# Matmul operands moved to one byte residue modulo 512 in the on-chip memory of each partition

## The edit

No instruction, size, queue or wait is touched; only the addresses of tiles are. In `Common` the identity goes behind the small tiles, and the `scale` and `bvs` tiles join them; in the window and the feed-forward phase the small tiles go behind the large ones; the stack from the top moves down by 96 bytes.

```diff
 class Common:
-        self.ident = mem.sb("ident", [P, P])
         self.half = mem.sb("half", [P, 1])
         self.eps = mem.sb("eps", [P, 1])
+        self.scale = mem.sb("scale", [P, 32])
+        self.bvs = mem.sb("bvs", [P, C])
+        self.ident = mem.sb("ident", [P, P])
...
 # window_attention: sq, xn, hf, hh, hl, qk, rot, qkr, v, qkt, pr, prt, oh, ol, ... now follow each other
         sq = m.sb("sq", [P, D])
-        ss = m.sb("ss", [P, 2])
-        var = m.sb("var", [P, 2])
-        rstd = m.sb("rstd", [P, 2])
         xn = m.sb("xn", [P, 2, D])
...
-        negmax = m.sb("negmax", [P, H])
         pr = m.sb("pr", [P, H, P])
-        sums = m.sb("sums", [P, H])
-        rsum = m.sb("rsum", [P, H])
         prt = m.sb("prt", [P, H, P])
...
         turned = m.sb("turned", [TURNED_ROWS, P])
+        ones = m.sb("ones", [P, P])
+        rows_buf = m.sb("rows", [1, 6, D])
         sig = m.sb("sig", [P, C])
         silu = m.sb("silu", [P, C])
-        ones = m.sb("ones", [P, P])
-        rows_buf = m.sb("rows", [1, 6, D])
+        (ss, var, rstd, negmax, sums, rsum follow here)
...
 # feed_forward: ss, st, mv, var, rstd go from ahead of xn to behind xo
...
 class Early:
+    LINE_UP = 96
     def __init__(self, nc, mem, T):
-        end = nc.sbuf_top // 64 * 64
+        end = nc.sbuf_top // 64 * 64 - self.LINE_UP
...
 # build
-        scale, bvs = base.sb("scale", [P, 32]), base.sb("bvs", [P, C])
-        small = (base.sb("m16", [P, 16]), base.sb("nmh", [16, 2, P], F32R), base.sb("nml", [16, 2, P], F32R))
+        scale, bvs = common.scale, common.bvs
+        negmax = (base.sb("nmh", [16, 2, P], F32R), base.sb("nml", [16, 2, P], F32R))
+        small = (base.sb("m16", [P, 16]), *negmax)
```

More of the change, by code:

```diff
@@ L204, in window_attention @@
         turned = m.sb("turned", [TURNED_ROWS, P])
-        sig = m.sb("sig", [P, C])
-        silu = m.sb("silu", [P, C])
         ones = m.sb("ones", [P, P])
@@ L210, in window_attention @@
         rows_buf = m.sb("rows", [1, 6, D])
+        sig = m.sb("sig", [P, C])
+        silu = m.sb("silu", [P, C])
+        ss = m.sb("ss", [P, 2])
+        var = m.sb("var", [P, 2])
+        rstd = m.sb("rstd", [P, 2])
+        negmax = m.sb("negmax", [P, H])
+        sums = m.sb("sums", [P, H])
+        rsum = m.sb("rsum", [P, H])
         row = {name: rows_buf[:, n] for n, name in enumerate(("g1", "b_ff2", "bg", "ln_g", "ln_b", "bb"))}
@@ L797, in feed_forward @@
         xw = m.sb("xw", [P, 2, D])
+        xn = m.sb("xn", [P, 2, D])
+        hf = m.sb("hf", [P, 2, C, P])
+        xres = m.sb("xres", [P, K, D])
+        xo = m.sb("xo", [P, K, D])
         ss = m.sb("ss", [P, 2])
@@ L802, in feed_forward @@
         rstd = m.sb("rstd", [P, 2])
[L803 to L806, removed]
         psum = common.psum
```

## The program it belongs to

```python
# layer 0, on x [2, 2048, 512]: window attention (128 rows, 8 heads of 64) and a feed-forward
x = _rmsnorm(group_x, scale1) * (1 + sc_msa) + sh_msa
q, k, v = split(x.reshape(B * nw, 128, D) @ W_qkv + b_qkv, 3); q, k = _rope(q), _rope(k)
x = res + g_msa * (softmax(q k^T / 8) v @ W_out + b_out)
h = gelu((_rmsnorm(x, scale2) * (1 + sc_mlp) + sh_mlp) @ W_ff1 + b_ff1)   # 512 -> 2048
x = x + g_mlp * (h @ W_ff2 + b_ff2)                                        # 2048 -> 512
# layer 1: full attention over 2048 rows, 16 heads of 32, then a conditioned layer norm
qkv = _sln(x, cond) @ Wqkv.T + bqkv
out = (softmax(q k^T) / D ** 0.5) v @ Wp.T + bp
h1 = out + x
return _sln(h1, cond) + h1
```

## Where the time went without the edit

| what | before |
|---|---|
| times, all runs | 1023.99 and 1039.89 us (median 1031.94) |
| the profiled execution's own time | 1022.77 us |
| its span in the trace (slowest core) | 1020.7 us |
| spans of the 8 cores | 1015.1 to 1020.7 us |
| mean granted TensorE clock, by core | 0.995 to 0.998 |
| PE busy, share of the span | 981.3 us, 96% |
| PEld (weight loads, beside PE) | 713.3 us, 70% |
| DVE / ACT / POOL busy | 642.2 / 423.9 / 283.1 us |
| chain that ended last: PE / DVE / DMA | 83% / 8% / 3% |

### One profiled run, no edit

The page is one execution under the profiler, slowest core; times in us unless marked ns, Lnnn a source line. Parts: engine busy times, 40 slices in busy tenths (PEclk is TensorE's granted clock), DMA queues, the critical chain, the costliest instruction groups (busy, mean ns, idle before and its releaser), DMA issues.

```text
span 1020.7 us, 13313 instructions; the slowest of 8 cores (1015.1 to 1020.7 us)
## 1 busy us (share of the span) xinstructions
PE 981.3 (96%) x5001; PEld 713.3 (70%) x5001; DVE 642.2 (63%) x945; ACT 423.9 (42%) x1003; POOL 283.1 (28%) x208
## 2 busy tenths in 40 slices
PE   3999999999999999999999999999999999999998
PEld 2567777877877887888788788887778644444343
DVE  2888878688764554242334435447889867576795
ACT  2454444555553431221212123234532466666674
POOL 0011010122111132020202201132330398998601
PEclk9999999999999999999999999999999999999998
DMA  8903111421116501100110141088787506110101
GB/s 266 265 13 133 33 62 39 141 63 63 52 63 166 185 11 52 52 22 1 52 62 11 49 138 42 20 153 191 148 157 168 103 1 128 30 42 1 53 1 42
DMA packets 44106, 83.44 MB, mean 82 GB/s; under 512 B 4330, under 2 KB 4798, under 8 KB 43843
## 3 DMA queue, kind: packets, MB, share of 16 engines
q1 hardware_dynamic: 41924, 78.48, 28.3%
q10 hardware_dynamic: 2118, 4.11, 2.0%
HBM read 58.84 MB, written 15.80 MB: 73 GB/s over the span
## 4 chain that ended last, share of the span: by engine, by line
PE 83%; DVE 8%; DMA 3%; issue 2%; ACT 2%; SPq 1%; DVEq 0%; ACTq 0%
PE psum L72 18%; PE psum L74 18%; PE psum L73 17%; PE psum L1682 7%; PE psum L1123 6%; PE psum L1703 6%; PE psum L1687 2%; DMA all_kst<-qkv_fl 2%; PE psum L714 2%; PE psum L752 2%; PE psum L697 2%; PE psum L678 1%; DMA l_rows_raw<-in_w_ada 1%; PE psum L731 1%; DVE win_pr L595 1%
## 5 line engine op out<-in xcount | busy, mean ns | idle before, releaser
L1142 DVE TENSOR_REDUCE all_mx<-psum 128x1 f32<-128x512 f32 x256 | 161.6, 684 | 50.8 <-PE psum L1123 50.1
L1616 ACT ACTIVATE l_prob<-psum 128x512 f32<-128x512 f32 x256 | 130.9, 613 | 59.3 <-PE psum L1682 58.9
L918 ACT ACTIVATE ff_g<-psum,l_cols 128x512 f32<-128x512 f32 x64 | 44.0, 689 | 247.5 <-PE psum L74 247.5
L954 DVE CAST ff_gh<-ff_g 128x512 fp32r<-128x512 f32 x64 | 34.8, 543 | 173.2 <-ACT ff_g L918 170.8
L1595 POOL TENSOR_TENSOR l_acc<-l_acc,l_prob 128x2048 f32<-128x2048 f32 x27 | 126.4, 4680 | 7.6 <-ACT l_prob L1616 4.1
L72 PE MATMUL psum<-l_rows_hi,l_w_lo 128*128 128x512 f32 x208 | 82.7, 397 | 0.7 <-DVE l_w_lo L144 0.7
L74 PE MATMUL psum<-l_rows_hi,l_w_hi 128*128 128x512 f32 x208 | 81.3, 391 | 0.0
L73 PE MATMUL psum<-l_rows_lo,l_w_hi 128*128 128x512 f32 x208 | 81.3, 391 | 0.0
L1123 PE MATMUL psum<-all_kst,all_qst 96*128 96x512 f32 x192 | 74.5, 406 | 1.7 <-DVE all_mx L1142 0.9
L72 PE MATMUL psum<-ff_w_hi,ff_gl 128*128 128x512 f32 x192 | 75.7, 394 | 0.0
L74 PE MATMUL psum<-ff_w_hi,ff_gh 128*128 128x512 f32 x192 | 74.9, 390 | 0.0
(11 more groups left out here) (229 smaller groups left out, 2074.9 us busy)
## 6 DMA issues: line engine op xcount, KB each, us to landing
ff_w_raw<-in_w_ff SPq DMA_DIRECT2D x5, 1024.0 KB, 17.7
win_xw<-in_x SPq DMA_DIRECT2D x16, 256.0 KB, 3.1
win_xres<-in_x SPq DMA_DIRECT2D x16, 256.0 KB, 2.9
x<-win_xo SPq DMA_DIRECT2D x16, 256.0 KB, 2.0
ff_xw<-x SPq DMA_DIRECT2D x16, 256.0 KB, 2.6
ff_xres<-x SPq DMA_DIRECT2D x16, 256.0 KB, 4.7
x<-ff_xo SPq DMA_DIRECT2D x16, 256.0 KB, 2.0
qkv_xw<-x SPq DMA_DIRECT2D x16, 256.0 KB, 6.3
```

The costliest lines, as they stand in the source:

```text
L918: act.activation(g[:, c_ % 2], ps_f[c_ % 2], ACT.Gelu_apprx_tanh, bias=cols[:, COL["b_ff1"] + c_:COL["b_ff1"] + c_ + 1]).then_inc(gelu_don ...
L954: dve.tensor_copy(gh[:, p], g[:, p]).then_inc(gh_done, 1)
L1142: dve.tensor_reduce(self.mx[:, p, col:col + 1], self.bank(at), AX.X, ALU.max).then_inc(self.done, 1)
L1616: act.activation(prob[:, kt % RING, h], ps_st[:, count(item, U, HG * kt + h) % BANKS, :], ACT.Exp).then_inc(exp_done, 1)
```

## Timing with the edit

Change in run time: -0.3%.

| | before | after |
|---|---|---|
| median time | 1023.61 us (16 runs) | 1020.30 us (17 runs) |
| ratio, from undisturbed runs | | 0.997, 95% interval 0.9958 to 0.9982 |
| time of the profiled execution, its span | 1022.77, 1020.7 us | 1020.11, 1018.1 us |
| spans of the 8 cores | 1015.1 to 1020.7 us | 1012.9 to 1018.1 us |
| PE busy, slowest core | 981.3 us | 977.9 us |

The change makes the kernel faster by 0.3%: small, but clear of its interval, and within 2%. The instructions are the same 13,313 and stand in the same order; no group of DVE, ACT or POOL changed by more than 0.6 us over the whole span, in the mean of the cores. (Some executions of either kernel run at a visibly lower clock on one die; they are left out of the ratio.)

The account below looks back on a forecast made before the run. The prediction took TensorE to bound the kernel in every phase. From 1023 to 1024 us it took off 2.5 us, a tenth of 25 us, and nothing for DVE and ACT, giving 1021 us, in a range of 1006 to 1032.

Parts of the forecast that it names:

- TensorE to bound the kernel in every phase: Whole kernel: TensorE is busy for 981.3 of 1020.7 us, so the change acts only through matmul or landing times.
- counted nothing for DVE: Whole kernel: DVE and ACT tiles move too but stand off the path nearly everywhere, so no gain was counted.
- a floor of 391 ns per matmul: Feed-forward and layer 1 projections: both operands at residue 352, 391 ns per 512-column matmul, taken as the aligned floor.
- 25 us: Everything above the floor: 4.3 us window projections, 6.9 us scores, some 14 us sister groups; 2.5% of the time.
- a tenth of it: Share of the 25 us above the floor that the prediction counted as gain: 2.5 us.
- the window phase's output product: Window phase: moving operand at 32, weights at 352, yet 391 ns; taken as a reason to expect little gain.
- the mean of 427 ns: Full attention's scores: median 402 ns, mean pulled up by single ones up to 792 ns, seen as restarts after waits.
- way to slower: Full attention's first scores: 24 key landings taking half as long again would add about 15 us, to 1038 us.
- the likeliest case: Whole kernel: a change within 2%, chance 0.83, against 0.12 for faster and 0.05 for slower by over 2%.

## Afterwards

### Why the prediction was right in its sum, and wrong in its account

The main cause of the measured outcome: the change took some 5.7 ns off the pace of the 540 window projection matmuls of each core (234.1 to 228.4 ns from start to start, 3.1 us), because their stationary operands no longer stand 96 bytes beside the residue of the weights streamed meanwhile; about half of it went into longer waits for DVE. Moving those two tiles alone, with everything else as before, gave that pace and a ratio to the kernel before of 0.9983 (0.9974 to 0.9992), where the full change has 0.997 (0.9958 to 0.9982). Putting them alone back in the kernel after gave 234.7 ns.

- The prediction took TensorE to bound the kernel in every phase. That was too broad. In the window phase (36 to 303 us, core 2) DVE was busy for 215 us beside PE's 261, and PE's wait for the normalised probabilities grew from 4.1 to 5.6 us in the mean of the cores. It counted nothing for DVE, which was right as to DVE's own operations, of which no group changed by over 0.2 us, but wrong as to the path: DVE decided how much of PE's gain arrived.
- It put all that stood above a floor of 391 ns per matmul at 25 us, and counted on a tenth of it. The step that failed is the test for what an address can take. Of the first group of the window projections' matmuls, 30 of 180 per core took over 420 ns (mostly 480 to 500), nearly all of them the first behind a transpose or a score; they account for 17 of the 22 ns by which the group's mean over all cores stood above 391 ns, in both kernels alike. The whole group gave 5 ns; its two sisters, which stood only 6 to 7 ns above the floor on the slowest core, gave as much. By the summed matmul times, the three groups gave 1.0, 1.0 and 0.9 us in the mean of the cores. A look at medians (398 ns, where an aligned group had 389) would have shown the part that an address can take. The tenth itself was a guess that came out near: 2.5 us forecast, 3.3 us measured between the medians.
- It argued that the window phase's output product, with its stationary operand at 32 and its weights at 352, runs at the floor in spite of the widest gap, so that a mismatch costs little. The rows were read rightly and the inference was wrong, since the cost doesn't grow with the distance, which is 192 bytes there when counted modulo 512. With the weights at 352, the projections' own operands gave a pace of 233.1 ns at a distance of 32 bytes, 234.2 at 96, 232.5 at 128, and 229.3 at 192, 228.5 at 256, 228.4 at 0. The output product stood at 192 and had nothing to gain: 229.6 ns before, 230.2 after.
- It put the mean of 427 ns of the full attention's later scores down to restarts and not to an address. The second half is borne out: keys and queries moved, and the mean is 427 ns after too.
- Its way to slower was that the keys' landings (transfers) would take half as long again at their new address. They didn't. The two groups, which took 7.8 and 9.5 us before, after:

```profile
all_kst<-qkv_fh SPq DMA_DIRECT2D x16, 256.0 KB, 7.7
...
all_kst<-qkv_fl SPq DMA_DIRECT2D x8, 256.0 KB, 9.2
```

The predicted 1021 us stands beside a measured 1020.3 us, and the likeliest case, a change within 2%, came. The agreement of the sum is luck: the tenth was taken of a total of which the change touched little, and the sum held neither the window projections' uniform 5.7 ns nor the wait that took half of it back.

A second, smaller gain lies beyond the window projections: the lead of the 8 cores grows from 2.0 to 2.75 us across the layer 1 projections, in the steps around the scores that are slipped in there. With the window projections' two tiles alone put back, it stayed. Whether moving the keys and queries alone gives these 0.7 us was not tried.

### What to carry to other kernels

Where matmuls run back to back, compare the medians and the start-to-start pace of like groups, not their means: here a uniform few nanoseconds in one group came from where its operands lay, and a tail of 480 to 500 ns had nothing to do with it. A stationary operand 32, 96 or 128 bytes above the streamed one modulo 512 cost 4 to 6 ns of some 230; an exact match and a distance of 192 to 256 bytes served about equally well. Other distances, and a stationary operand a little below the streamed one, were not tried alone. Before counting the gain, look for the engine that waits right beside the one made faster, for it may keep part of it, as DVE kept half here.

### What the runs showed of the hardware

Weight load and matmul overlap in the steps measured here: a load takes 188 ns within a pace of 228 ns. The pace depends on where the two operands lie: for the window projections, 512-column matmuls with 4-byte operands, it was 233 to 235 ns with the stationary operand 32 or 96 bytes above the streamed one modulo 512, 232.5 ns at 128, and 228 to 229 ns at 0, 192 and 256. With all tiles 96 bytes higher, and so both operands at 448 in place of 352, it was 228.5 ns. The load's own duration hardly shows it (188.5 ns before and 187.9 ns after in the mean of the cores), so whether the load or the stream gives way stays open, and so does why 192 and 256 bytes are harmless.

The rule does not carry over step by step to the scores slipped in between the layer 1 projections: a step that loads queries 96 bytes above the streamed rows took 231 ns, and so it did with both matched, while the steps behind it took 237 to 239 ns before and 232 to 236 ns after. Whether the cost of a load shows a step later, which the uniform stream of the window projections could not tell, stays open.

The Trainium skill, page "TensorE: Matmul & The Clock Gate", section "Back-to-back issue gap", gives some 131 ns per matmul of 512 columns for a sustained stream of weight loads and matmuls, and some 216 ns for the isolated gap. At a granted clock of 1.00 the best pace in this case was 227 to 228 ns, each with a weight load beside it, so the measurement, which decides, is above both figures even with matched operands. The same page, section "LDWEIGHTS (loading the stationary operand)", gives the load's time in ns as its columns divided by 1.2, which is 107 ns for 128; these operands of 4 bytes took 188 ns.
